# Graph network kernel: the key's column outermost with one carry matmul a tile, one comparison per gathered supertile, last two node units as 3 and 2 blocks

## The diff under test

In a dense tile's key the destination column becomes the outer index, the source block the inner one (`key = rel * HB + hi` in place of `hi * WT + rel`). So a window's first column lies in 50 neighbouring words of one bank, and the carry is one matmul of 50 columns instead of two of 25 strided ones; it stands between the two main matmuls. Each of ScalarE's two evictions now reads both banks with a stride of 50 words and writes one half of the strip's rows; TensorE waits for both evictions of the window two tiles back before its first matmul. The eight comparisons of a gathered supertile become one `tensor_tensor`. The last two node units, of 4 and 1 blocks, become 3 and 2, with buffers and PSUM banks of their own: between the aggregations their steps alternate, with both `dinv` loads issued ahead of the strip load and their stores issued by ScalarE's queue; behind the second aggregation the 3-block unit runs ahead of the last gathered sum. The message rows are stored ahead of the other kept tables and have a semaphore of their own, the only one that the message gathers wait for; the first edge loads are issued ahead of the last units' stores. The integer iota of the keys now lies in `key_oh`'s space.

```diff
# keys, windows, evictions
-            dve.scalar_tensor_tensor(key_f, srchi_f, float(WT), rel_f, ALU.mult, ALU.add).then_inc(s_keyrow, 1)
+            dve.scalar_tensor_tensor(key_f, rel_f, float(HB), srchi_f, ALU.mult, ALU.add).then_inc(s_keyrow, 1)
...
+                    if T >= 2:
+
+                        pe.wait_ge(s_moved, 2 * (T - 1))
                     for a in range(2):
-                        if T >= 2:
-
-                            pe.wait_ge(s_moved, 2 * (T - 2) + a + 1)
-                        last = pe.matmul(win[:, a, :], lo_oh[:, T % LR, :], key_oh[:, T % KR, a * HH * WT:(a + 1) * HH * WT],
-                                         start=True, stop=t == 0)
-                    if t:
-                        for a in range(2):
-                            last = pe.matmul(win[:, a, :].rearrange("p (h w) -> p h w", w=WT)[:, :, 0], lo_oh[:, (T - 1) % LR, :],
-                                             carry_oh[:, T % KR, a * HH:(a + 1) * HH], start=False, stop=True)
+                        last = pe.matmul(win[:, a, :], lo_oh[:, T % LR, :], key_oh[:, T % KR, a * NH:(a + 1) * NH],
+                                         start=True, stop=t == 0 or a == 1)
+                        if t and a == 0:
+                            last = pe.matmul(win[:, 0, 0:HB], lo_oh[:, (T - 1) % LR, :], carry_oh[:, T % KR, :],
+                                             start=False, stop=True)
...
-                        if t:
-
-                            act.wait_ge(s_moved, 2 * T - 1)
-                        act.activation(strips[q % 2][:, 0:HH, bass.ds(off, WT)],
-                                       windows[T % 2][:, 0, :].rearrange("p (h w) -> p h w", w=WT), ACT.Copy).then_inc(s_moved, 1)
-                        if t:
-
-                            act.wait_ge(s_moved, 2 * T)
-                        act.activation(strips[q % 2][:, HH:HB, bass.ds(off, WT)],
-                                       windows[T % 2][:, 1, :].rearrange("p (h w) -> p h w", w=WT), ACT.Copy).then_inc(s_moved, 1)
+                        for part in range(2):
+                            if t:
+
+                                act.wait_ge(s_moved, 2 * T + part - 1)
+                            rows = slice(part * HH, (part + 1) * HH)
+                            act.activation(strips[q % 2][:, rows, bass.ds(off, WT)].rearrange("p h (a w) -> p h a w", a=2),
+                                           windows[T % 2].rearrange("p a (w h) -> p h a w", h=HB)[:, rows], ACT.Copy).then_inc(s_moved, 1)
# one comparison per gathered supertile
-                    for j in range(TILES):
-                        row = oh_split[:, M % 2, j, :].rearrange("p (r c) -> p r c", r=WR)
-                        last = dve.tensor_scalar(row, iota_w[:, :, 0:W // WR], rel_col[:, s, j:j + 1], None, ALU.is_equal)
-                    last.then_inc(s_foh, 1)
+                    dve.tensor_tensor(oh_split[:, M % 2, :, :], bc_mid(iota_key[:, 0:W], TILES), bc_free(rel_col[:, s, :], W),
+                                      ALU.is_equal).then_inc(s_foh, 1)
# node units
+        def span_of(n):
+
+            if n < NCH - 2:
+                return n * CB, CB
+            return ((NCH - 2) * CB, CB - 1) if n == NCH - 2 else ((NCH - 1) * CB - 1, TAIL + 1)
...
+        def bank_of(n):
+
+            return banks[2] if n == NCH - 1 else banks[5]
# between the aggregations: the queue's order, and VectorE's, with the other engines alike
+                load_dinv(NCH - 2)
+                load_dinv(NCH - 1)
+                store_second(NCH - 3)
                 load_strip(0, NPER - 1)
-                load_dinv(NCH - 2)
-                store_second(NCH - 3)
                 sp.wait_ge(s_applied, NPER)
                 load_splits(0, 0, NCH - 2)
+                load_x(0)
+                load_splits(1, NCH - 2, NCH)
                 sp.wait_ge(s_strip_st[0], 16 * (NPER - NPER // 2))
                 load_strip(1, NPER)
-                load_dinv(NCH - 1)
-                store_second(NCH - 2)
-                store_second(NCH - 1)
-                load_x(0)
-                load_splits(1, NCH - 2, NCH)
...
+            def last_seconds():
+                n = NCH - 2
+                second_z(n)
+                second_z(n + 1)
+                second_rest(n)
+                second_rest(n + 1)
+                second_part2(n)
+                second_part2(n + 1)
# behind the second aggregation: TensorE, the queue, the gathers' wait
+                    if q == NPER - 1:
+                        pe.wait_ge(s_facc, 2 * GT - 1)
+                        pe.wait_ge(s_dense, 2 * NPER)
+                        third_tr(NCH - 2)
+                        third_hT(NCH - 2)
+                        third_mm(NCH - 2, 0)
+                        third_mm(NCH - 2, 1)
                     aggregate(GT + GS * q + 2)
                 pe.wait_ge(s_facc, 2 * GT)
-                pe.wait_ge(s_dense, 2 * NPER)
-                for n in range(NCH - 2, NCH):
-                    third_tr(n)
-                    third_hT(n)
-                    third_mm(n, 0)
-                    third_mm(n, 1)
+                third_tr(NCH - 1)
+                third_hT(NCH - 1)
+                third_mm(NCH - 1, 0)
...
+                load_x(NCH - 1)
                 sp.wait_ge(s_applied, 2 * NPER)
+                for u in range(RING):
+                    load_edges(0, u, slice(u * SE, (u + 1) * SE), False)
                 store_kept(NCH - 2)
-                load_x(NCH - 1)
                 store_kept(NCH - 1)
...
-            pool.wait_ge(s_kept, 64 * NCH)
+            pool.wait_ge(s_rows3, 16 * NCH)
```

More of the change, by code:

```diff
@@ L61, in gnn_program @@
     HH = HB // 2
+    WH = WT // 2
     NK = HB * WT
-    assert HH * WT <= 512 and WS <= 512 and N - 1 + WS <= NP and 20 * WT < TAIL_COL
+    NH = HB * WH
+    assert WT % 2 == 0 and NH <= 512 and WS <= 512 and N - 1 + WS <= NP and 20 * WT < TAIL_COL
     GT = NPER * GS
@@ L219, in gnn_program @@
         banks = [pairs[i // 2][:, i % 2, :] for i in range(8)]
-        windows = [pairs[n][:, :, 0:HH * WT] for n in range(2)]
-        unit_bank = banks[5]
+        windows = [pairs[n][:, :, 0:NH] for n in range(2)]
         s_loads = sem("s_loads")
@@ L456, in _ @@
             for c in range(NCH):
-                b, blocks = c * CB, blocks_of(c)
+                b, blocks = span_of(c)
                 sp.wait_ge(s_part2, c + 1)
@@ L462, in load_dinv @@
             def load_dinv(n):
-                b, blocks = n * CB, blocks_of(n)
+                b, blocks = span_of(n)
                 if n:
-                    sp.wait_ge(s_u1["z"], n)
-                sp.dma_start(dinv_bc[:, 0:blocks * P],
+                    sp.wait_ge(s_u1["z"], before(n))
+                sp.dma_start(slot_cols(dinv_bc, n),
                              dinv_dram[b * P:(b + blocks) * P].rearrange("(o f) -> o f", o=1).to_broadcast([P, blocks * P])
-                             ).then_inc(s_dbc, 16)
+                             ).then_inc(s_dbc[n // (NCH - 1)], 16)
             def store_second(n):
-                b, blocks = n * CB, blocks_of(n)
+                b, blocks = span_of(n)
                 sp.wait_ge(s_u1["h2"], n + 1)
@@ L477, in load_x @@
             def load_x(n):
-                b, blocks = n * CB, blocks_of(n)
+                b, blocks = span_of(n)
                 if n:
-                    sp.wait_ge(s_kept, 64 * n)
+                    sp.wait_ge(s_kept, 48 * before(n))
+                    sp.wait_ge(s_rows3, 16 * before(n))
+                else:
+                    sp.wait_ge(s_u1["mm"], NCH)
                 if n < NCH - 1:
-                    sp.dma_start(q3(unit_cols(unit0, 0, blocks)), table_rows(x, b, blocks)).then_inc(s_u2["xl"], 16)
+                    sp.dma_start(q3(slot_cols(unit0, n)), table_rows(x, b, blocks)).then_inc(s_u2["xl0"], 16)
@@ L484, in load_x @@
                 else:
-                    sp.dma_start(unit0[0:XR, 0:P], x[XB * P:N, :]).then_inc(s_u2["xl"], 16)
+                    at = slot_of(n) * P
+                    sp.dma_start(unit0[:, at:at + P], x[b * P:(b + 1) * P, :]).then_inc(s_u2["xl1"], 16)
+                    sp.dma_start(unit0[0:XR, at + P:at + 2 * P], x[XB * P:N, :]).then_inc(s_u2["xl1"], 16)
             def store_kept(n):
-                b, blocks = n * CB, blocks_of(n)
+                b, blocks = span_of(n)
+                at = slot_of(n)
@@ L491, in store_kept @@
                 sp.wait_ge(s_u2["hb"], n + 1)
[L492 to L495, removed]
+                sp.dma_start(table_rows(kept_dram["hb"], b, blocks), q3(slot_cols(unit1, n))).then_inc(s_kept, 16)
@@ L497, in _, with load_edges @@
+            def load_edges(i, u, row, wait):
+                if wait:
+                    sp.wait_ge(s_eT, 2 * RING * i - 2 * RING + 2 * u + 2)
+                sp.dma_start(edges[:, u, :, :], edge[row, :].rearrange("(j p) f -> p j f", p=P)).then_inc(s_e[u], 16)
             sp.wait_ge(s_nwin, 3)
@@ L540, in _ @@
```

(115 more changed lines are left out.)

141 lines of the change are left out of this document (88 added, 53 removed).

## The program it belongs to

```python
h = relu(layernorm(x))
h = relu(gcn(h, W1, b1)); h = gcn(h, W2, b2)      # gcn: out[dst] += (h @ W)[src] * dinv[src] * dinv[dst], plus b
x = x + h
h = relu(layernorm(x))
msg = relu(concat(h[src], edge_attr) @ W_msg + b_msg)
mean = segment_mean(msg, dst)
u = layernorm(concat(h, mean) @ W_upd + b_upd) * gamma + beta
out = x + relu(u + h)
```

## Where the time went without the edit

| | before |
|---|---|
| median of 3 runs | 2290.3 us (2286.58 to 2292.33) |
| profiled execution: time / span | 2287.65 us / 2285.7 us |
| mean granted TensorE clock | 0.847 |
| TensorE matmul busy | 1701.2 us (74%) |
| VectorE busy | 1145.1 us (50%) |
| ScalarE busy | 835.0 us (37%) |
| GpSimd busy | 1426.9 us (62%) |
| DMA | 330.80 MB, mean 145 GB/s |

### Profiler output for the unedited kernel

How to read it: one execution, slowest core, us unless ns; L and a number is a source line. 1 busy time by engine, 2 the same in 40 slices (tenths; PEclk the granted TensorE clock), 3 DMA queues, 4 the chain that set the end, 5 groups by cost and what they waited for, 6 DMA issues and landing times.

```text
span 2285.7 us, 43850 instructions
## 1 busy us (share of the span) xinstructions
PE 1701.2 (74%) x13649; PEld 1425.9 (62%) x13649; DVE 1145.1 (50%) x4204; ACT 835.0 (37%) x2244; POOL 1426.9 (62%) x1490
## 2 busy tenths in 40 slices
PE   2996799999999487898884666676666657666664
PEld 2995567767677365666664566565665656666664
DVE  3856889888897113444342334333434433443343
ACT  1747777777787101110011222222222222222222
POOL 0000776666663077777764777777777777777775
PEclk9977899999999788999996777777787777768776
DMA  3002455464544847777756744343334433434431
GB/s 84 1 0 95 146 187 180 152 222 147 203 163 142 309 152 251 268 245 260 246 167 191 202 106 113 103 108 112 104 107 113 113 103 108 112 99 112 112 104 45
DMA packets 237239, 330.80 MB, mean 145 GB/s; under 512 B 27841, under 2 KB 202416, under 8 KB 233696
## 3 DMA queue, kind: packets, MB, share of 16 engines
q1 hardware_dynamic: 172260, 208.45, 27.2%
q0 software_dynamic: 56576, 115.96, 18.6%
q10 hardware_dynamic: 8188, 3.92, 0.7%
HBM read 249.28 MB, written 78.95 MB: 144 GB/s over the span
## 4 chain that ended last, share of the span: by engine, by line
POOL 42%; PE 24%; issue 19%; DMA 5%; DVE 5%; SPq 2%; ACT 1%; POOLq 0%; ACTq 0%; DVEq 0%
POOL gbuf L653 30%; POOL gbuf L616 11%; PE banks L1170 10%; PE banks L1159 5%; PE banks L1002 4%; DMA gbuf<-table,idx_ring 3%; PE banks L1187 2%; DMA arena<-in_src 2%; SPq L566 1%; DMA arena<-in_edge_attr 1%; PE banks L1026 1%; PE banks L1163 1%; DVE key_oh L1631 1%; DVE oh L1644 1%; DVE carry_oh L1634 0%
## 5 line engine op out<-in xcount | busy, mean ns | idle before, releaser
L653 POOL DMA_INDIRECT gbuf<-table,idx_ring x832 | 790.5, 950 | 288.7 <-issue 248.3
L616 POOL DMA_INDIRECT gbuf<-table,idx_ring x624 | 605.6, 970 | 552.5 <-ACT idx_ring L831 287.7
L1170 PE MATMUL banks<-arena 128*128 128x320 bf16 x3822 | 612.3, 303 | 6.4 <-issue 5.2
L1302 PE MATMUL banks<-oh,gbuf 128*128 128x75 f32 x1664 | 257.2, 310 | 227.7 <-ACT gbuf L952 227.4
L1170 PEld LDWEIGHTS banks<-arena 128*128 128x128 bf16 x3822 | 345.0, 99 | 126.4 <-issue 6.8
L1302 PEld LDWEIGHTS banks<-oh,gbuf 128*128 128x128 f32 x1664 | 241.2, 225 | 238.6 <-issue 238.4
L1808 DVE TENSOR_TENSOR gbuf<-banks,gbuf 128x512 f32<-128x512 f32 x208 | 141.4, 690 | 449.5 <-DMA gbuf<-table,idx_ring 408.2
L1322 PE MATMUL banks<-w_edge,arena 128*128 128x128 f32 x1664 | 280.7, 337 | 105.8 <-ACT arena L942 105.7
L1322 PEld LDWEIGHTS banks<-w_edge,arena 128*128 128x128 f32 x1664 | 259.8, 246 | 134.1 <-issue 96.1
L856 ACT ACTIVATE arena<-banks 128x300 f32 x520 | 234.9, 452 | 113.9 <-PE banks L1163 83.3
L952 ACT ACTIVATE gbuf<-gbuf 128x512 f32<-128x512 f32 x208 | 128.5, 629 | 359.0 <-DVE gbuf L1808 358.9
(11 more groups left out here) (194 smaller groups left out, 1529.5 us busy)
## 6 DMA issues: line engine op xcount, KB each, us to landing
arena<-in_edge_attr SPq DMA_DIRECT2D x104, 512.0 KB, 4.4
strips_dram<-arena SPq DMA_DIRECT2D x13, 4000.0 KB
arena<-strips_dram SPq DMA_DIRECT2D x13, 4000.0 KB, 14.5
gbuf<-table,idx_ring POOLq DMA_INDIRECT x1456, 2.6
table<-arena SPq DMA_DIRECT2D x12, 384.0 KB, 4.5
table<-split_buf SPq DMA_DIRECT2D x12, 384.0 KB
arena<-table SPq DMA_DIRECT2D x12, 384.0 KB, 6.9
dinv_bc<-dinv_dram SPq DMA_DIRECT2D x12, 256.0 KB
```

What stands on the lines that cost most here:

```text
L616: pool.indirect_dma_start(out=G_split[:, u, j, :], out_offset=None, in_=split_tables[ph], in_offset=bass.IndirectOffsetOnAxis(ap=idx_ring[ ...
L653: pool.indirect_dma_start(out=G[:, u, j, :], out_offset=None, in_=msg_table, in_offset=bass.IndirectOffsetOnAxis(ap=idx_ring[:, u, j:j + 1 ...
L1170: last = pe.matmul(bank[:, 0:WS], splits[:, h, part, :], strip[:, h, :], start=h == 0 and part == 0, stop=h == HI - 1 and part == PARTS - 1)
L1302: last = pe.matmul(banks[6 + u % 2][:, 0:W], G[:, u, j, :], oh[:, u % 2, j, :], start=j == 0, stop=j == TILES - 1)
```

## Expected

It took TensorE to bound the strips, and chains of loads, units and stores the seams, with gathers bounding the stages behind. Savings of 18 + 4 + 18 + 19 = 59 us, less 5 for collisions, gave 2236 us, range 2212 to 2262.

## Timing with the edit

The kernel now needs 0.74% less time.

The changed kernel takes 2272.5 us (median of 4 runs, 2271.85 to 2273.06) against 2290.15 us before (median of 4 runs, one more than in the first table): ratio 0.9926, 95% interval 0.9914 to 0.9939. It is 17.7 us faster, a third of the 54 us that were forecast. A seam is the stretch between two stages: from the store of the last strip, or from the last gather, to the first gather of the next stage.

What follows compares the result with a forecast made beforehand.

Steps and rivals of the forecast that it cites:

- TensorE sets the pace there: Strips being built: TensorE, busy 47.74 of 50 us, is the limit; one carry matmul less per tile saves 13 to 25 us.
- 4 us to the first strip: First strip, with no dense products beside it: one gathered comparison in place of eight may gain about 4 us.
- VectorE's relief: Gathered comparisons: one in place of eight frees some 1.5 us of VectorE 78 times, nearly all off the path.
- The first seam: After the first aggregation: early dinv loads and interleaved units bring the first gather to about 779, saving 18 us.
- The second seam: After the second aggregation: three of five blocks precede the last gathered sum; 33 us becomes about 14, saving 19 us.
- The 5 us taken off for transfers that collide: Whole kernel: 5 us deducted from the summed gain of 59 us because transfers now collide.
- The way to end slower that the prediction named: Strips: strided PSUM evictions at 200 ns more each make ScalarE need about 1.18 us a tile, giving 2340 us; slower 0.07.

## Afterwards

### Why the prediction was wrong

The direction was right; the time was forecast as 2236 us, 54 less, and 17.7 came.

The main cause of the measured outcome is the two seams ahead of and behind the second aggregation, the stretches in which the last node units hold up the next stage's first gather: they are 18.6 and 8.6 us shorter in the traces; with the old windows put back and only the units, the queue's order and the single comparison changed, the kernel took 2264.7 us against 2287.0, 22.3 us less and more than the whole change gains. The new windows (keys, carry and evictions) take part of it back: with them it is 2272.5.

- The step that failed first: while the strips are built, "TensorE sets the pace there", so a matmul taken from each of 507 tiles was to give 13 to 25 us, 18 in the sum. The 25 to 50 ns a tile behind it were an estimate that no row of the kernel before gives. The strips got 3.8 us longer instead. The forecast priced the matmul and left out the wait that came with it: because each eviction now reads both banks, TensorE must see both evictions done before it writes a window again. That wait alone, put into the kernel before, cost 11.3 us in the strips and 0.52% of the whole. The matmul alone, left out of the kernel before, was worth 8.3 us in the strips and 0.27% of the whole, some 15 ns a tile where 25 to 50 were forecast. Added up, the two make a loss of 3.0 of the 3.8 us. A busy share of 95% did not mean that TensorE waited for nobody: its waits for evictions in nine strips were 5.7 us before, 16.9 with the wait alone, and 22.1 in the changed kernel.
- The Trainium skill, page "TensorE: Matmul & The Clock Gate", section "Back-to-back issue gap", gives a matmul of 1 to 64 columns an issue floor of about 25 ns. The changed kernel's carry matmul and the next matmul start 0.03 us apart (561.63 and 561.66 in its timeline), which agrees; by that floor 507 matmuls are an estimate of 12.7 us; the strips showed 8.3, and the measurement decides.
- The forecast gave 4 us to the first strip, because eight comparisons of a supertile on VectorE became one. They did not come: that strip went from 46.5 us to 48.8, while with the old windows and the single comparison it took 46.8. TensorE's new wait, put alone into the kernel before, made it 48.4. The granted clock in that strip was lower in both, 0.71 against 0.81 before (0.78 with the old windows put back), so how much of the loss is the wait itself and how much the clock is not shown. VectorE's relief was worth some 1.6 of the 525 us of all strips, little as the prediction said, and not clear of the spread.
- The first seam, between the aggregations, was right: 18 us were forecast, 18.6 measured, and the reason shows in the trace: the wait of 21.08 us for a dinv load is gone, and both units go in turns behind the last dense sum. The first gather came at 785.1 where about 779 was expected; the start and the strips ahead of it took 6.9 us longer.
- The second seam, behind the second aggregation, was forecast to lose 19 us and lost 8.6. Three of the last five blocks were to go ahead of the last gathered sum, so that only two and one store stand behind it, and the forecast took the time of that sum as given. Two blocks and a store do stand behind it, in 11.3 us, less than the 14 forecast; the step that failed is that the sum itself came later. From the last gather to its sum it took 3.4 us before and 16.6 after (1180.49 to 1197.05), because TensorE takes its work in order and had the 3-block unit first. That unit filled no wait: it needs the last dense sum, done at 1184.7, and where nothing stood ahead of them the last gather's rows were multiplied 2.7 us after the gather's issue, which here gives an estimate of 1183.2. With the two units in turns behind the sum the seam shrank by 4.6 us more, and the kernel took 2266.9 us.
- The 5 us taken off for transfers that collide were another thing in kind: the second aggregation is 3.5 us longer, most of it (2.6 us) from gathers held up by the new comparison on VectorE, as the last section shows. That the size is near is luck.
- The way to end slower that the prediction named, evictions slowed by their new stride in PSUM at 200 ns each, did not occur: 445 ns against 448 and 441 before.

What stays open: the start of the kernel, 3.1 us later in the changed kernel's profile, is 0.9 us later with the old windows put back, and 2.2 us later in the kernel before with one carry matmul left out, where nothing ahead of the strips differs; so most of it may be the spread of single executions. That the wait and the matmul add up is argued from two separate runs; the run of the changed kernel that let each bank go by itself took 2272.8 us but also slowed the evictions, from 448 ns to 522, and a third window, which would take the wait away, was not tried.

### What to carry to other kernels

A layout that saves an operation can widen what a buffer's release waits for; before counting the saved operation, write down for each buffer which instructions must end before its next writer, and compare the waits, not only the busy time. Work put ahead of a late arrival on an in-order engine delays that arrival by its whole chain through the other engines, so it pays only where it can start before the arrival and its chain is shorter than the wait it fills. Before counting what is freed on an engine, ask whether any other waits for it: here one comparison in place of eight was worth some 1.6 us of 525.

### What the runs showed of the hardware

A gather's issue is held up by an operation of VectorE on two SBUF operands. In the changed kernel's second aggregation the timeline has

```profile
879.61 0.95 POOL L647 DMA_INDIRECT gbuf<-table,idx_ring  x1 [0.30 <-issue]
...
880.79 0.78 DVE L1732 TENSOR_TENSOR oh<-iota_key,rel_col 128x600 bf16<-128x600 f16 x1 [0.76 <-DVE acc L1743]
880.87 1.53 POOL L647 DMA_INDIRECT gbuf<-table,idx_ring  x1 [0.30 <-issue]
```

An indirect DMA that starts inside the new comparison takes up to 1.53 us in place of 0.95. Of the 312 gathers there, 22 took over 1.0 us, 5.7 us more in all, and each of them ended 0.82 us after the end of an operation with two SBUF operands that was running when it started: 13 after the comparison (2.6 us in all), 9 after an addition of a node unit (3.1 us). In the kernel before there were 8, all after such additions, with 2.9 us in all. The 66 gathers that started inside one of its old comparisons, which have one such operand and a scalar, took 0.94 or 0.95 us, and so did, in the changed kernel, the 16 that started inside an addition with one operand in PSUM. All 312 gathers took 301.5 us against 298.0, which is the 3.5 us that the stage grew by; 2.6 of them are the comparison's. The Trainium skill, page "SBUF — State Buffer", section "Who interferes with whom", says that an instruction of VectorE with two SBUF inputs contends with one of GpSimd that reads SBUF, that the shared ports are locked for one at a time, and that the order of issue decides who is blocked; the trace agrees, with 1.53 us against 0.95.

ScalarE's eviction of 300 elements did not mind reading PSUM with a stride of 50 words (445 to 448 ns, against 441 to 452 before), but one that wrote 50 runs of six 2-byte elements in place of 25 runs of twelve took 522 ns; the read's stride was 50 words in both.
